# Moving the mean correction of the feed-forward output from VectorE to GpSimd, and reordering the work around the first tiles

## The chip, the cores and the metric

The kernel runs on one core of a Trainium2 chip. The metric is the device time of one execution in microseconds (us), lower is better. Times of a run are given beside a run of the kernel before on the same chip. The engines are TensorE (PE), VectorE (DVE), ScalarE (ACT), GpSimd (POOL) and the queue of SyncE (SP), which here only issues DMAs. Each engine executes its own list of instructions in order; the lists meet only at semaphores.

## What is computed

Two transformer layers on x of 4 x 256 tokens by 256 features, all in float32 accuracy:

```python
xn = _layernorm(x)
x = x + _L0_attn_ref(xn, ...) + _L0_ffn_ref(xn, ...)
xn = _layernorm(x)
x = x + _L1_attn_ref(xn, L1_attn_w_qkv, L1_attn_w_o) + _L1_ffn_ref(xn, L1_ffn_w_fc, L1_ffn_w_proj)

def bitlinear(x, w):            # _L1_ffn_ref: bitlinear, gelu, bitlinear
    xn = layer_norm(x)
    x_hat = absmax_quant(xn)    # keeps xn to within rounding
    w_hat = ternarize_weights(w)
    return einsum('bsd,od->bso', x_hat, w_hat)
```

Layer 0 is a small attention and a ternary linear layer. Layer 1 is an attention with 32 query heads and 4 key heads of 64, with rotary embedding (rope) and a causal softmax, and beside it a feed-forward block of width 1024 with ternary weights. In the second bitlinear the layer norm of the hidden row h is folded in behind the product: with m and r the mean and the reciprocal deviation of the row, and W the ternary weights, the row of the output is r*(h W) - r*m*(column sums of W). The first term is added by `ffn_add`, the second by `mean_part`.

## The kernel before

The order on each engine is written out by hand, and the stages overlap. Products of float32 accuracy are made of parts: an operand is stored as a high part (rounded for the matmul) and a low part (the rest), so that each block has a "hi" instruction on ACT and a "lo" instruction, on POOL for weights (`weight_hi` L450, `weight_lo` L602) and on DVE for activations. Weight parts are made in the 18 units of `W_UNITS` (10 of w_qkv, 8 of w_o), each 128x512; unit n's low part waits for the high part n.

**Start (0 to about 40 us).** Layer 0. For each of the four batches PE makes `ffn_0(b)` (L1044, 8 matmuls) and `attention_0(b)` (L1060, 2 matmuls, recorded as 4), and DVE adds the result to x (`add0`, L806) and makes statistics of the new x (`stats1`, L812). POOL turns the statistics into the factor of the layer norm (`batch_root`, L612: a power of 128x4 and a product of 128x2, behind which `nb_done` counts up). ACT writes the normalised rows (`normal1`, L464), PE turns them (`turn_tokens`, L1068), ACT takes the high part (`tokens_hi`, L472) and DVE the low part (`tokens_lo`, L831) of layer 1's input xT. On ACT the ternary signs of w_fc (`sign(1)`, L541) and the sum of absolute values of w_proj (L543) stand between unit 0 and units 1 and 2 of the weights' high parts; on POOL `batch_root(0)` stands between unit 0 and unit 1 of the low parts.

**Feed-forward (about 40 to 99 us).** Eight tiles t of 128 tokens, in ten steps. In step s PE does `hidden_T` of tile s-1 (L1116, 8 transposes), `fc` of tile s (L1097, 8 matmuls 128x512), in the first steps `turn_tokens`, `proj` of tile s-2 (L1125, 16 matmuls) and a projection (fill) of the attention to come, given by `FILLS_IN` (L229). ACT does `hidden_hi`, `gelu`, `tokens_hi` and copies of projected blocks (`raw`, L489). DVE does `hidden_stats` (L853), `hidden_lo` (L869), `hidden_factors` (L864) and `ffn_add` (L874): before the change the factors of tile s-2 stand right ahead of its add. POOL computes the reciprocal root of the tile (`tile_root`, L662), for which `hidden_factors` waits. `proj(t)` waits for `ffn_add(t-1)`, because both use bank 5. The fill of the keys, `("k", 0)`, waits for all four `add0` (L1166).

**Attention (about 95 us to the end).** 96 slots n, six to an iteration of 8 heads. A slot has the scores of one unit on PE, the maximum on DVE, the exponential on ACT, the normalising on DVE, the transposes on PE, their high and low parts on ACT and DVE, and the product with the values on PE. Beside the slots run the query and key projections of later iterations ("blocks", numbered n in order of `BLOCKS`): PE fills bank 6, ACT copies it to `raw[n%2]` (L489, waits until POOL's products of block n-2 are made), SP turns halves by four DMAs (`turn_halves`, L348), POOL makes five operations of 128x512 each (`rope_products` L640: L647, L649; `rope_sums` L651: L657, L658, L659), and SP places the result in qT or kT (`place_heads`, L359). On SP, `turn_halves(n+1)` stands ahead of `place_heads(n)`. Block 8 is the key block of batch 1 (eight DMAs); block 9 is the second half of iteration 3's queries and is first read by slot 21. After the rope of each block from 4 on, POOL makes two low parts of weights (L691). `mean_part(t)` (L936) stands on DVE in slots 6 to 13, one in each.

```python
def mean_part(t):
    dve.wait_ge(f_add, t + 1)
    part = x[:, t // 2, t % 2, :]
    dve.scalar_tensor_tensor(part, wcol[:, :], ffac[:, t, 4:5], part, ALU.mult, ALU.add).then_inc(f_mean, 1)
```

Of the kernel before, what the change touches and what calls it, by code (L numbers as in the profile page):

```python
# [10 lines left out]
ALU = mybir.AluOpType  # L11
ACT = mybir.ActivationFunctionType
AX = mybir.AxisListType

P = 128
# [50 lines left out]
def build(nc, seq, w_qkv0, w_out0, pm, w_ffn0, bias0, w_qkv1, w_o1, w_fc, w_proj, vec, const, out):  # L66
    with ExitStack() as ctx:
# [3 lines left out]
        def sem(name):  # L71
            return ctx.enter_context(nc.semaphore(name))
# [31 lines left out]
        def at(name, offset, shape, dt=F32):  # L104
            ends[0] = max(ends[0], offset + 4 * int(np.prod(shape[1:])))
            return nc.alloc_sbuf_tensor_at(name, shape, dt, offset=base + offset)
# [53 lines left out]
        pmT = at("pmT", 184 * K, [P, 2, 2, HC])  # L160
        ones_r = at("ones_r", 185 * K, [P, P], F32R)
        wcol = at("wcol", 186 * K, [P, DIM])
        abs_out = at("abs_out", 164 * K, [P, FF // P * DIM])
        assert base + ends[0] <= nc.sbuf_usable_end, (base, ends[0], nc.sbuf_usable_end)

# [11 lines left out]
        sum_in, sum_out, proj_sum, scaled = sem("sum_in"), sem("sum_out"), sem("proj_sum"), sem("scaled")  # L177
        tern0, tern_fc, tern_proj = sem("tern0"), sem("tern_fc"), sem("tern_proj")
        lo0_done = sem("lo0_done")
        tern_in, nb_done, ones_done, wcol_full, wcol_done, f_mean = (  # L180
            sem(n) for n in ("tern_in", "nb_done", "ones_done", "wcol_full", "wcol_done", "f_mean"))
        zeroed, blk_zero, blk_done = sem("zeroed"), sem("blk_zero"), sem("blk_done")
        gT_done, g_T = sem("gT_done"), sem("g_T")
        g_full, g_done, m_full, m_done = sem("g_full"), sem("g_done"), sem("m_full"), sem("m_done")
# [42 lines left out]
            return []  # L227

        FILLS_IN = {0: [("k", 0)], 1: [("q", 0, 0)], 3: [("q", 0, 1)], 4: [("v", 0)], 6: [("q", 1, 0)]}  # L229
        HI_IN = {0: 5, 1: 6, 2: 7, 3: 8, 4: 9, 5: 10, 6: 11, 7: 12}  # L230
        HI_IN_SLOT = {4: 13, 5: 14, 6: 15, 7: 16, 8: 17, 9: 18}
        WCOL_STEP = 5
        SLOTS_AT = {8: (0,), 9: (1,)}
# [163 lines left out]
        def _(act):  # L397
# [5 lines left out]
            def sign(n, w, out, done):  # L403

                act.wait_ge(tern_in, n + 1)
                nc.scalar.activation(out, w, ACT.Sign, bias=neg_magic[:, 0:1]).then_inc(done, 1)
# [35 lines left out]
            sign(0, nat_ffn0[:, :, :], ffn0T[:, :, :], tern0)  # L442
            act.wait_ge(ld["cst"], 16)
            nc.scalar.activation(ones_r[:, :], cst[:, C_ONE:C_ONE + P], ACT.Copy).then_inc(ones_done, 1)
            nc.scalar.activation(table_use[:, 0:1], table_use[:, 1:2], ACT.Gelu)
            act.wait_ge(p0_T, 1)
            nc.scalar.activation(probT0[0:2 * H, :], bank[4][0:2 * H, :], ACT.Copy).then_inc(p0_done, 1)
            act.wait_ge(m_full, 1)
            nc.scalar.activation(m0[0:2 * H, :], bank[7][0:2 * H, 0:DIM], ACT.Copy).then_inc(m_done, 1)
            def weight_hi(n):  # L450

                what, j = W_UNITS[n]
                if what == "woT":
                    act.wait_ge(ld["o"], 16)
                else:
                    act.wait_ge(ld_qkv[0 if j >= 8 else 1 + j // 4], 16)
                nat, hi, _ = unit_places(n)
                nc.scalar.activation(hi, nat, ACT.Copy).then_inc(w_hi, 1)

            def weights_hi(first, end):  # L460
                for n in range(first, end):
                    weight_hi(n)
# [67 lines left out]
            def slot(n):  # L530
# [6 lines left out]
                if n < N_UNITS:  # L537
                    empty(fills_at(n // UNITS, n % UNITS))

            weights_hi(0, 1)  # L540
            sign(1, nat_fc[:, :, :], fcT[:, :, :], tern_fc)  # L541
            act.wait_ge(ld["proj"], 16)
            nc.scalar.activation(abs_out[:, :], nat_proj[:, :, :].rearrange("p c n -> p (c n)"), ACT.Abs,  # L543
                                 accum_out=wsum[:, 2:3]).then_inc(proj_sum, 1)
            weights_hi(1, 3)
            normal1(0)
            tokens_hi(0)
            normal1(1)
# [29 lines left out]
        def _(pool):  # L578
# [29 lines left out]
            def weights_lo(first, end):  # L608
                for n in range(first, end):
                    weight_lo(n)  # L610
# [12 lines left out]
            for b in range(B):  # L623
# [1 line left out]
                at = slice(SEQ * b, SEQ * b + SEQ)  # L625
                pool.tensor_tensor(xT[1][:, :, at], yT_full[:, b, :].rearrange("p (k t) -> p k t", k=KC),
                                   xT[0][:, :, at].bitcast(F32), ALU.subtract).then_inc(lo0_done, 1)
            weights_lo(0, 1)
            batch_root(0)
            weights_lo(1, 3)  # L630
            batch_root(1)
            batch_root(2)
            made = [0]
# [28 lines left out]
            def tile_root(t):  # L662
                root(ffac[:, t:t + 1, 1:2], t + B + 3)

            weights_lo(3, 5)
            batch_root(3)
            pool.wait_ge(ld["rope"], 16)
            rope_products(0)
            tile_root(0)
            rope_sums(0)  # L670
            tile_root(1)
            weights_lo(5, 6)
            rope_products(1)
            tile_root(2)
            rope_sums(1)
            tile_root(3)
            weights_lo(6, 7)
            rope_products(2)
            tile_root(4)
            rope_sums(2)  # L680
            tile_root(5)
            weights_lo(7, 9)
            tile_root(6)
            rope_products(3)
            tile_root(7)
            rope_sums(3)
            weights_lo(9, 10)
            for n in range(4, len(BLOCKS)):
                rope_products(n)
                rope_sums(n)  # L690
                weights_lo(2 * n + 2, min(2 * n + 4, len(W_UNITS)))  # L691


        @block.vector
        def _(dve):
# [146 lines left out]
            stats1(0)  # L842
            add0(1)
            stats1(1)
            add0(2)
            add0(3)
            hidden_scale(0)
            tokens_lo(0)
            dve.wait_ge(sum_out, 3)
# [83 lines left out]
                dst = x[:, b, :, :]  # L933
                dve.tensor_tensor(dst, dst, bank[BANK_OUT][:, :].rearrange("p (e n) -> p e n", e=2), ALU.add).then_inc(out_added, 1)

            def mean_part(t):  # L936

                if t == 0:
                    dve.wait_ge(wcol_done, 1)
                dve.wait_ge(f_add, t + 1)  # L940
                part = x[:, t // 2, t % 2, :]
                dve.scalar_tensor_tensor(part, wcol[:, :], ffac[:, t, 4:5], part, ALU.mult, ALU.add).then_inc(f_mean, 1)

            def slot(n):
                if 6 <= n < 6 + TILES:
                    mean_part(n - 6)
                if n % (HKV * UNITS) == UNITS and n > HKV * UNITS:
                    add_out(n // (HKV * UNITS) - 1)
                if n < N_UNITS:
                    maxima(n)  # L950
                if 1 <= n < N_UNITS + 1:
                    normalise(n - 1)
                if 2 <= n < N_UNITS + 2:
                    probs_lo(n - 2)
                if group_at(n):
                    heads_lo(*group_at(n))
                if n < N_UNITS:
                    empty(fills_at(n // UNITS, n % UNITS))

            stats1(2)  # L960
            tokens_lo(1)
            stats1(3)
            rounded(nat_proj[:, :, :], winv[:, 2:3])
            hidden_scale(1)
            for step in range(1, STEPS):
                t = step - 1
                if t < TILES:
                    hidden_stats(t)
                    hidden_lo(t, 0)
                    hidden_lo(t, 1)  # L970
                if t >= 1:
                    hidden_factors(t - 1)
                    ffn_add(t - 1)
                if step in (1, 2):
                    tokens_lo(step + 1)
                    hidden_scale(step + 1)
                empty(FILLS_IN.get(step, ()))
                for n in SLOTS_AT.get(step, ()):
                    slot(n)
# [6 lines left out]
        def _(pe):  # L986
# [102 lines left out]
            ffn_0(2)  # L1089
            attention_0(2)  # L1090
            sum_up(2, bank[3][:, 0:1])
            ffn_0(3)
            attention_0(3)
            turn_tokens(0)


            def fc(t):  # L1097
# [264 lines left out]
```

## Time and profile before

| | |
|---|---|
| time, median of 3 runs | 393.33 us (391.79 to 395.29) |
| the profiled execution's own time | 391.79 us |
| its span in the trace | 390.0 us |
| busy share: PE, DVE, ACT, POOL | 94%, 80%, 65%, 71% |
| mean granted clock of PE | 0.987 |

The rows further down are from one profiled execution. Times are in us from the start of the span. A busy PE is not PE at its peak: matmuls are pipelined, and neighbouring ones overlap in the records. A POOL instruction also overlaps its successor by some 0.04 us, so that a run of 128x512 operations advances by about 1.25 us for each.

### The profile page before, as it was taken

How to read it: one execution, taken by the hardware profiler on the slowest of the kernel's cores; microseconds unless marked ns; L12 is line 12 of the kernel's file. 1: busy time of each engine (PE TensorE's matmuls, PEld its weight loads, DVE VectorE, ACT ScalarE, POOL GpSimd, SP SyncE). 2: the span in 40 equal slices, each digit the busy share in tenths (PEclk: the TensorE clock that was granted, in tenths of full speed). 3: DMA queues.
4: the chain of work that ended last, by engine and by line, in shares of the span. 5: the costliest groups of instructions: out<-in, count | busy, mean ns of one | idle time of the engine just before them, and what ended most of it. 6: DMA issues, size and time to landing. Idle time of an engine off the chain costs nothing.

```text
span 390.0 us, 8415 instructions
## 1 busy us (share of the span) xinstructions
PE 365.6 (94%) x2868; PEld 343.1 (88%) x2868; DVE 311.1 (80%) x683; ACT 251.7 (65%) x808; POOL 276.9 (71%) x234
## 2 busy tenths in 40 slices
PE   3998669999999999899999999999999999999995
PEld 1667559999988999799999999999999999998985
DVE  4978699887899878778777877887788879788882
ACT  1367485546787666667666667767666767667671
POOL 3438287876899997997779787776898777776000
PEclk9999689999999999999999999999999999999999
DMA  7996024303343336544444653343565443333300
GB/s 258 416 406 271 1 56 108 82 2 82 81 99 85 91 83 149 135 99 101 104 97 105 157 142 83 81 97 85 127 150 135 102 112 92 82 83 81 82 2 27
DMA packets 34219, 45.15 MB, mean 116 GB/s; under 512 B 5505, under 2 KB 25986, under 8 KB 33794
## 3 DMA queue, kind: packets, MB, share of 16 engines
q1 hardware_dynamic: 34032, 44.62, 42.7%
q8 instruction: 23, 0.38, 0.4%
q14 instruction: 18, 0.15, 0.1%
q10 hardware_dynamic: 146, 0.00, 0.0%
HBM read 13.14 MB, written 1.05 MB: 36 GB/s over the span
## 4 chain that ended last, share of the span: by engine, by line
PE 71%; POOL 12%; DVE 7%; SPq 3%; DMA 3%; ACT 2%; issue 2%; POOLq 0%
PE bank L1263 14%; PE bank L1226 11%; PE bank L989 11%; PE bank L1283 10%; PE bank L1176 10%; PE bank L1111 4%; PE bank L1135 3%; PE bank L1229 3%; POOL woT_lo L606 2%; POOL rope_a L658 2%; DMA wq0T<-in_L_attn_w_qkv_dram 2%; POOL split_lo L659 2%; POOL split_hi L657 2%; POOL rope_b L649 2%; POOL rope_a L647 2%
## 5 line engine op out<-in xcount | busy, mean ns | idle before, releaser
L514 ACT ACTIVATE bank<-bank,neg_max 128x256 f32<-128x256 f32 (+1 forms) x256 | 101.2, 397 | 9.3 <-DVE neg_max L899 9.3
L523 ACT ACTIVATE probT_hi<-bank 128x512 fp32r<-128x512 f32 x96 | 57.6, 600 | 71.5 <-PE bank L989 71.5
L899 DVE TENSOR_REDUCE neg_max<-bank 128x2 f32<-128x512 f32 (+1 forms) x96 | 65.9, 686 | 29.4 <-PE bank L1229 29.2
L1263 PE MATMUL bank<-probT_hi,v 128*128 128x256 f32 x384 | 76.4, 295 | 0.6 <-DVE oT_lo L927 0.6
L649 POOL TENSOR_TENSOR rope_b<-turned,cst 128x512 f32<-128x512 f32 x36 | 47.0, 1304 | 42.3 <-DMA turned<-raw 42.2
L1226 PE MATMUL bank<-kT,qT 128*128 128x256 f32 (+1 forms) x512 | 73.4, 276 | 1.4 <-DMA qT<-split_lo 1.4
L915 DVE TENSOR_TENSOR prob<-bank,rsum 128x512 f32<-128x512 f32 x96 | 66.3, 691 | 3.3
L1226 PEld LDWEIGHTS bank<-kT,qT 128*128 128x128 f32 x512 | 66.5, 191 | 1.6 <-DMA qT<-split_lo 1.6
L921 DVE TENSOR_TENSOR probT_lo<-bank,probT_hi 128x512 fp32r<-128x512 f32 x96 | 65.3, 680 | 0.5 <-ACT probT_hi L523 0.4
L1263 PEld LDWEIGHTS bank<-probT_hi,v 128*128 128x128 f32 x384 | 58.6, 189 | 3.5 <-issue 2.2
L989 PE MATMUL bank<-cst,prob 128*128 128x128 f32 x384 | 57.9, 273 | 2.7 <-DVE prob L915 2.7
L1263 PE MATMUL bank<-probT_lo,v 128*128 128x256 f32 x192 | 54.1, 282 | 0.0
L514 ACT ACTIVATION_READ_ACCUMULATOR bank<-bank,neg_max 128x1 f32 x256 | 53.6, 209 | 0.0
L989 PEld LDWEIGHTS bank<-cst,prob 128*128 128x128 f32 x384 | 45.7, 141 | 5.9 <-DVE prob L915 3.6
L659 POOL TENSOR_TENSOR split_lo<-rope_a,split_hi 128x512 fp32r<-128x512 f32 x36 | 46.3, 1286 | 2.8
L657 POOL TENSOR_TENSOR split_hi<-rope_a,rope_b 128x512 fp32r<-128x512 f32 x36 | 46.3, 1286 | 2.5
L658 POOL TENSOR_TENSOR rope_a<-rope_a,rope_b 128x512 f32<-128x512 f32 x36 | 47.0, 1306 | 0.0
L647 POOL TENSOR_TENSOR rope_a<-raw,cst 128x512 f32<-128x512 f32 x36 | 46.4, 1288 | 0.0
L927 DVE TENSOR_TENSOR oT_lo<-bank,oT_hi 128x256 fp32r<-128x256 f32 x64 | 27.1, 424 | 17.7 <-ACT oT_hi L528 17.4
L1263 PEld LDWEIGHTS bank<-probT_lo,v 128*128 128x128 f32 x192 | 36.3, 189 | 0.0
L1229 PE MATMUL bank<-mask_b,ident_b 128*128 128x256 bf16 (+1 forms) x96 | 30.6, 319 | 0.0
L1176 PE MATMUL bank<-xT_hi,qkvT_hi 128*128 128x256 f32 x144 | 30.4, 293 | 0.0
(154 smaller groups left out, 736.6 us busy)
## 6 DMA issues: line engine op xcount, KB each, us to landing
turned<-raw SPq DMA_DIRECT2D x144, 64.0 KB, 2.0
qT<-split_hi SPq DMA_DIRECT2D x64, 128.0 KB, 2.4
qT<-split_lo SPq DMA_DIRECT2D x64, 128.0 KB, 2.4
wq0T<-in_L_attn_w_qkv_dram SPq DMA_DIRECT2D x4, 512.0 KB, 8.3
wout<-in_L_attn_w_out_dram SPq DMA_DIRECT2D x4, 512.0 KB, 13.1
nat_qkv<-in_L_attn_w_qkv_dram SPq DMA_DIRECT2D x2, 1024.0 KB, 20.7
nat_o<-in_L_attn_w_o_dram SPq DMA_DIRECT2D x1, 2048.0 KB, 21.3
kT<-split_hi SPq DMA_DIRECT2D x16, 128.0 KB, 2.4
```

The source lines that it names most:

```text
L514: ins = nc.scalar.activation(own, own, ACT.Exp, bias=neg_max[it % 2][:, first + j:first + j + 1], accum_out=sums[it % 2][:, first + j:firs ...
L523: nc.scalar.activation(probT[0][:, n % 4, :], bank[2 + n % 2][:, :], ACT.Copy).then_inc(t_hi, 1)
L647: pool.tensor_tensor(a, whole, cos, ALU.mult)
L649: own_done(pool.tensor_tensor(z, half, sin, ALU.mult))
L658: own_done(pool.tensor_tensor(a, a, z, ALU.add))
L899: dve.tensor_reduce(neg_max[n // UNITS % 2][:, unit_columns(n % UNITS)], score_bank(n)[:, :].rearrange("p (h k) -> p h k", h=heads), AX.X, ...
L915: dve.tensor_tensor(a, e, share, ALU.mult).then_inc(s_norm, 1)
L921: dve.tensor_tensor(lo, bank[2 + n % 2][:, :], hi.bitcast(F32), ALU.subtract).then_inc(t_lo, 1)
L989: ins = pe.transpose(ps[:, P * j:P * j + P], a, ident)
L1176: ins = pe.matmul(bank[place][:, SEQ * j:SEQ * j + SEQ], qkvT[w][:, k, at:at + P], xT[s][:, k, SEQ * b:SEQ * b + SEQ], start=i == 0, stop= ...
L1226: pe.matmul(ps[:, keys * j:keys * j + keys], qT[it % 2][:, h + j, P * c:P * c + P], kT[b % 2][:, g, s, 0:keys], start=j == 0 and s == 0, s ...
L1263: ins = pe.matmul(group_bank(), v[b % 2][:, DH * z:DH * z + P], p, start=m == 0, stop=m == last)
```

## The change

`mean_part` goes from DVE's slots 6 to 13 to POOL, one behind each of the blocks 4 to 11, and becomes two instructions with a temporary `mcol` and a wait for each. Low parts of weights move on POOL: units 0 and 1 stand ahead of `batch_root(0)`, units 3 and 4 behind `batch_root(3)`, and units 6 to 8 behind the rope of block 3; the loop then starts with unit 9 instead of 10. The tile roots move up by one place among the ropes. On ACT, `sign(1)` and the sum over w_proj stand ahead of all high parts of weights, the load of the Gelu table stands behind them, and later high parts come one step later (`HI_IN`). On DVE, `add0(2)` goes from ahead of `hidden_scale(0)` to ahead of `stats1(2)`, `add0(3)` behind `tokens_lo(1)`, and `hidden_factors` of a tile comes a step earlier, right behind its `hidden_lo`, with `ffn_add` behind `tokens_lo` and `hidden_scale`. On PE, `turn_tokens(0)` goes ahead of `ffn_0(3)`.

```diff
-        HI_IN = {0: 5, 1: 6, 2: 7, 3: 8, 4: 9, 5: 10, 6: 11, 7: 12}
+        HI_IN = {0: 4, 1: 5, 2: 6, 3: 7, 4: 8, 5: 9, 6: 10, 7: 12}
...
-            nc.scalar.activation(table_use[:, 0:1], table_use[:, 1:2], ACT.Gelu)
             act.wait_ge(p0_T, 1)
...
             nc.scalar.activation(m0[0:2 * H, :], bank[7][0:2 * H, 0:DIM], ACT.Copy).then_inc(m_done, 1)
+            sign(1, nat_fc[:, :, :], fcT[:, :, :], tern_fc)
+            act.wait_ge(ld["proj"], 16)
+            nc.scalar.activation(abs_out[:, :], nat_proj[:, :, :].rearrange("p c n -> p (c n)"), ACT.Abs,
+                                 accum_out=wsum[:, 2:3]).then_inc(proj_sum, 1)
...
-            weights_hi(0, 1)
-            sign(1, nat_fc[:, :, :], fcT[:, :, :], tern_fc)
-            act.wait_ge(ld["proj"], 16)
-            nc.scalar.activation(abs_out[:, :], nat_proj[:, :, :].rearrange("p c n -> p (c n)"), ACT.Abs,
-                                 accum_out=wsum[:, 2:3]).then_inc(proj_sum, 1)
-            weights_hi(1, 3)
+            nc.scalar.activation(table_use[:, 0:1], table_use[:, 1:2], ACT.Gelu)
+            weights_hi(0, 3)
...
-            weights_lo(0, 1)
+            weights_lo(0, 2)
             batch_root(0)
-            weights_lo(1, 3)
+            weights_lo(2, 3)
             batch_root(1)
             batch_root(2)
...
+            def mean_part(t):
+
+                if t == 0:
+                    pool.wait_ge(wcol_done, 1)
+                pool.wait_ge(f_add, t + 1)
+                pool.tensor_tensor(mcol[:, :], wcol[:, :], ffac[:, t, 4:5].to_broadcast([P, DIM]), ALU.mult).then_inc(mean_made, 1)
+                pool.wait_ge(mean_made, t + 1)
+                part = x[:, t // 2, t % 2, :]
+                pool.tensor_tensor(part, part, mcol[:, :], ALU.add).then_inc(f_mean, 1)
+                pool.wait_ge(f_mean, t + 1)
+
-            weights_lo(3, 5)
             batch_root(3)
+            weights_lo(3, 4)
+            tile_root(0)
+            weights_lo(4, 5)
             pool.wait_ge(ld["rope"], 16)
             rope_products(0)
-            tile_root(0)
+            tile_root(1)
             rope_sums(0)
-            tile_root(1)
+            tile_root(2)
+            rope_products(1)
+            tile_root(3)
+            rope_sums(1)
+            tile_root(4)
+            rope_products(2)
+            tile_root(5)
+            rope_sums(2)
             weights_lo(5, 6)
-            rope_products(1)
-            tile_root(2)
-            rope_sums(1)
-            tile_root(3)
-            weights_lo(6, 7)
-            rope_products(2)
-            tile_root(4)
-            rope_sums(2)
-            tile_root(5)
-            weights_lo(7, 9)
             tile_root(6)
             rope_products(3)
             tile_root(7)
             rope_sums(3)
-            weights_lo(9, 10)
+            weights_lo(6, 9)
             for n in range(4, len(BLOCKS)):
                 rope_products(n)
                 rope_sums(n)
-                weights_lo(2 * n + 2, min(2 * n + 4, len(W_UNITS)))
+                weights_lo(2 * n + 1, min(2 * n + 3, len(W_UNITS)))
+                if n - 4 < TILES:
+                    mean_part(n - 4)
...
             stats1(1)
-            add0(2)
-            add0(3)
             hidden_scale(0)
             tokens_lo(0)
...
             def slot(n):
-                if 6 <= n < 6 + TILES:
-                    mean_part(n - 6)
...
+            add0(2)
             stats1(2)
             tokens_lo(1)
+            add0(3)
             stats1(3)
...
-                if t >= 1:
-                    hidden_factors(t - 1)
-                    ffn_add(t - 1)
+                hidden_factors(t)
                 if step in (1, 2):
                     tokens_lo(step + 1)
                     hidden_scale(step + 1)
+                if t >= 1:
+                    ffn_add(t - 1)
...
             sum_up(2, bank[3][:, 0:1])
+            turn_tokens(0)
             ffn_0(3)
             attention_0(3)
-            turn_tokens(0)
```

## Rows read from the trace of the kernel before

**Rows 1.** The page, granted PE clock in 40 slices of 9.75 us, in tenths.

```profile
PEclk9999689999999999999999999999999999999999
```

**Rows 2.** Windows: length, then busy us (instructions) of PE, PEld, DVE, ACT, POOL, clock, DMA.

```profile
92.00:160.00 68.00, 64.61 (x537) 62.17 (x536) 57.98 (x118) 47.11 (x162) 61.81 (x49) 1.00 0.43 101
160.00:350.00 190.00, 190.00 (x1602) 185.31 (x1600) 152.36 (x306) 131.48 (x471) 152.00 (x121) 1.00 0.46 108
```

**Rows 3.** Waits of PE, 28 to 62 us: us in total, times, longest.

```profile
PE bank L989 <- DVE hT_lo L871: 3.8, 1, 3.8
PE bank L1111 <- DVE xT_lo L837: 3.4, 1, 3.4
```

**Rows 4.** Waits of PE, 92 to 160 us.

```profile
PE bank L1226 <- DMA qT<-split_lo: 1.4, 1, 1.4
PE bank L989 <- DVE prob L915: 1.4, 2, 0.8
```

**Rows 5.** The chain that ended last, in order of time: start, us, what; 94 to 160 us.

```profile
98.69 1.25 POOL qkvT_lo L606
...
110.38 1.29 POOL rope_a L647
...
138.88 1.23 POOL rope_a L647
...
144.04 1.31 POOL split_lo L659
...
156.12 2.40 DMA qT<-split_lo
158.57 1.11 PE bank L1226 x8
```

**Rows 6.** Timeline of ACT, around the start and around the second table load.

```profile
34.90 1.14 ACT L458 ACTIVATE qkvT_hi<-nat_qkv 128x512 fp32r<-128x512 f32 x2
36.35 1.09 ACT L468 ACTIVATE y<-x,tok 128x256 f32<-128x256 f32 x2 [0.31 <-POOL tok L616]
...
91.40 1.28 ACT L563 ACT_TABLE_LOAD   x1
92.70 0.20 ACT L563 ACTIVATE table_use<-table_use 128x1 f32<-128x1 f32 x1
```

**Rows 7.** Timeline of POOL, 35 to 37 us.

```profile
35.03 1.01 POOL L592 TENSOR_TENSOR tok<-tok,neg_half 128x4 f32<-128x4 f32 x1 [1.60 <-DVE tok L706]
36.12 0.19 POOL L616 TENSOR_TENSOR tok<-tok 128x2 f32<-128x2 f32 x1
```

**Rows 8.** Timeline of DVE, 38 to 42 us.

```profile
38.96 1.28 DVE L809 TENSOR_TENSOR x<-x,bank 128x512 f32<-128x512 f32 x2
...
40.68 0.74 DVE L837 TENSOR_TENSOR xT_lo<-bank,xT_hi 128x256 fp32r<-128x256 f32 x2
```

**Rows 9.** The chain that ended last, 29 to 67 us.

```profile
29.32 2.10 PE bank L1057 x16
31.42 0.88 PE bank L1064 x4
...
41.57 3.76 PE bank L1111 x8
...
56.69 1.94 PE bank L989 x8
...
64.34 1.86 PE bank L1111 x8
66.20 1.90 PE bank L1135 x16
```

**Rows 10.** Groups by line, DVE's `mean_part`: count, busy us, mean ns, idle before.

```profile
L942 DVE SCALAR_TENSOR_TENSOR x<-wcol,ffac,x 128x256 f32<-128x256 f32 x8 | 6.9, 868 | 0.0
```

**Rows 11.** Timeline of POOL and SP around block 9.

```profile
150.52 1.29 POOL L659 TENSOR_TENSOR split_lo<-rope_a,split_hi 128x512 fp32r<-128x512 f32 x1
154.10 0.65 SPq L377 DMA_DIRECT2D qT<-split_hi  x1
```

More of the change, by code:

```diff
@@ L162, in build @@
         wcol = at("wcol", 186 * K, [P, DIM])
+        mcol = at("mcol", 187 * K, [P, DIM])
         abs_out = at("abs_out", 164 * K, [P, FF // P * DIM])
@@ L179, in build @@
         lo0_done = sem("lo0_done")
-        tern_in, nb_done, ones_done, wcol_full, wcol_done, f_mean = (
-            sem(n) for n in ("tern_in", "nb_done", "ones_done", "wcol_full", "wcol_done", "f_mean"))
+        tern_in, nb_done, ones_done, wcol_full, wcol_done, f_mean, mean_made = (
+            sem(n) for n in ("tern_in", "nb_done", "ones_done", "wcol_full", "wcol_done", "f_mean", "mean_made"))
         zeroed, blk_zero, blk_done = sem("zeroed"), sem("blk_zero"), sem("blk_done")
@@ L934, in add_out @@
                 dve.tensor_tensor(dst, dst, bank[BANK_OUT][:, :].rearrange("p (e n) -> p e n", e=2), ALU.add).then_inc(out_added, 1)
[L936 to L942, printed above, removed]
             def slot(n):
-                if 6 <= n < 6 + TILES:
-                    mean_part(n - 6)
                 if n % (HKV * UNITS) == UNITS and n > HKV * UNITS:
```

## The prediction

> **What bounds the kernel now.** I read the page first, then the windows, PE's waits, the chain of waits, and last the timelines of single engines. From 160 to 350 us PE is busy all the time [rows 2]: what comes late at 160 us stays late to the end, and what comes early there is kept. Ahead of that are two stages with other limits. Up to 62 us PE waits twice for DVE, 3.4 and 3.8 us [rows 3], and its granted clock falls in the fifth and sixth slice [rows 1], to the lower of its levels, 1.2 GHz: the first `fc` takes 3.76 us, one at 64 us 1.86 us [rows 9]. From 92 to 160 us PE idles 3.4 us of 68 [rows 2]; 1.4 of them are slot 21's wait for the queries of block 9, and 1.4 the wait for DVE's probabilities [rows 4]. In this stage the chain runs on POOL without a gap from 98.69 to 145.35 us, then over SP and a DMA to slot 21's scores at 158.57 [rows 5]. So POOL and PE are both full there, and POOL is the one that ends last. I judge each edit by two questions: does it delay `fc(0)`, and does it lengthen POOL's list up to block 9?
>
> **The start.** On ACT `sign(1)` waits for DVE's rounding of w_fc anyway, so that its earlier place gains nothing, and unit 0's high part only loses an idle hole. Behind the sum over w_proj ACT is free at 34.9 [rows 6]. Now come the table load (1.28 and some 0.1 for the dummy) and three high parts at 0.55 each (1.14 for two [rows 6]): 37.0, 37.5 and 38.0. POOL's unit 0 can start at 37.0 and takes 1.25, unit 1 ends at 39.5, and only then comes `batch_root(0)`, 1.3 us [rows 7]: 40.85 where it was 36.31, +4.5. The normalised rows take 1.1 [rows 6], the turning some 0.8, `tokens_hi` 0.7, `tokens_lo` 0.74 [rows 8]: 44.3. Before, `tokens_lo(0)` stood 1.28 us behind `add0(2)` and `add0(3)` and ended at 41.4 [rows 8]; so 1.3 to 1.8 of the 4.5 are given back, and +2.9 is left. PE now waits for those rows ahead of `ffn_0(3)`, to 42.0, and then has the turning, 1.05 of `ffn_0(3)` and 0.88 of `attention_0(3)` [rows 9] behind it. At the lower clock, in which PE was behind its idle time before, these are 3.9 and end at 46.2, at full clock at 44.7. `fc(0)` follows, but by then the clock can be back, so that it takes 1.9 and not 3.8: its end moves from 45.3 to about 48.2, +2.9.
>
> Next, the fill of the keys waits for all four `add0`, and `add0(3)` is now behind `tokens_lo(1)`; it comes later, but PE has nothing else in that time. From the end of `fc(0)` to `hidden_T(1)` it was 11.4 us (45.33 to 56.69 [rows 9]), over DVE's list up to `hidden_lo(0)`. With one add of 0.64 [rows 8] in it this is 12.0, or up to 1.5 less where POOL now idles beside DVE: `hidden_T(1)` begins at 58.7 to 60.3, +2.0 to +3.6. Then one more queue: `hidden_factors(1)` needs `tile_root(1)`, which on POOL is behind unit 4 and the products of block 0; unit 4's high part on ACT is behind `sign(2)`. Laid out by the same durations this high part ends near 62, the low part at 63.2, two products and a root at 66.4, and behind it DVE still has `tokens_lo(3)`, `hidden_scale(3)` and `ffn_add(0)`: an estimated 68.6 to 69.5. `proj(1)` waits for that, and stood at 66.20 [rows 9]: +2.4 to +3.3. From there PE is full as before. **The start costs 3.0 us** (bounds 1.3 and 4.5: without the clock and the tile root's wait, and with the whole delay of `batch_root(0)`).
>
> At one point a rule was weighed. The second table load of this trace starts at 91.40 for 1.28 and the next instruction at 92.70 [rows 6]: nothing comes on top. The Trainium skill (ScalarE: Activation LUTs, What ACT_TABLE_LOAD costs) puts a drain of 1.38 us on each switch, 2.66 in all. By that the start would be an estimated 1.4 us worse, 4.4; by the trace it is 3.0, and the trace decides.
>
> **POOL up to block 9.** Between the rope of block 3 and the end of block 9, POOL had 9 low parts and 6 ropes. It now has 12 low parts (units 6 to 17; three were moved behind block 3), 6 ropes and 5 mean parts. A low part is 1.25 [rows 5], a rope 6.47 (138.88 to 145.35 [rows 5]). The trace has no POOL product of 128x256. 128x2 takes 0.19 [rows 7] and 128x512 1.29 [rows 11]; the width in the middle lies near 0.74, and with some 0.08 for each wait on the own result (36.04 to 36.12 [rows 7]) a mean part is 1.64. Its bounds are 0.55 (two at 0.19) and 2.74 (two at 1.29). I take 1.64. In sum 12 x 1.25 + 6 x 6.47 + 5 x 1.64 = 62.0 from the end of block 3's rope, at 98.69 before. Before it was 151.8 - 98.7 = 53.1 (block 9's last operation is at 150.52 [rows 11]). In that were 1.5 of waiting for block 4's turned halves (98.69 to 110.38 is 11.7 for three low parts and one rope, 10.2), now filled by low parts, and some 1.6 of contention: 110.38 to 138.88 is 28.5 [rows 5], where three ropes and six low parts are 26.9. So block 9 is 8.9 us later than before, beside the start's shift. SP began to place it at 154.10 [rows 11], 2.3 behind POOL, because it had the key block's eight DMAs and the next turning ahead of it; these 2.3 are used up first. **This stage costs 8.9 - 2.3 = 6.6 us** (1.2 to 12 by the bounds of a mean part, five times -1.09 or +1.1). The way to slot 21 is the same, and slot 21 moves from 158.57 to about 168. On the way ACT stands at `raw` of blocks 9 and 10, whose buffers wait for POOL's products of blocks 7 and 8 (about 3 and 8 us late), with the softmax queued behind; these waits lie within the same 6.6. Behind slot 21 three mean parts are left. A block with one is 6.47 + 1.64 = 8.1 on POOL; PE asks for one in 7.85 (190 us for 121 instructions, five to a block [rows 2]). They cost at most 0.8 more, and I count nothing, as placed blocks then wait for PE again.
>
> **What it gives back.** DVE loses 8 instructions of 0.87 mean, 6.9 us [rows 10]. PE waited 2.0 us for other engines than the DMA in this stage [rows 2, 4]; while POOL ends last, that is worth nothing. Their contention with POOL is counted above. The other edits (tile roots one place up, high parts a step later) move work that PE does not wait for after 66 us: the fill of slot 3 needs unit 6, done near 103 (98.69 + 3.0 + 1.25), some 3 us ahead of it.
>
> Another rule bears on the mean part: the Trainium skill (GPSIMD Engine Reference, Performance versus the Vector engine) has 4497 ns for a product of 2048 columns, an estimated 0.56 us for 256. Then a mean part would be 1.28 and the stage cost 4.8 instead of 6.6.
>
> **Sum.** 3.0 + 6.6 = 9.6 us on the profiled execution's own 391.8: 401.4. That execution is the fastest of the three; their median is 1.5 above it, and the same sum there is 402.9. I say 402. A measurement of this kernel can tell about 1%, 4 us, from no change.
>
> **Rivals.** *Only the start counts* (0.06): POOL takes the mean parts in its waits for turned halves, of which it has many, though nearly all behind 152 us; the trace's chain speaks against it. Price 3.0: 395. *Only POOL counts* (0.13): the start catches up, since `batch_root(0)` had slack or PE's clock stays high: 398.5. *The clock falls in the new waits* (0.15): if ACT's two stops and slot 21's wait make PE idle for 3 us at once, it goes on at half speed as at 56.69 [rows 9], 1.5 to 2 us each, and a mean part is nearer its upper bound: 407. *DVE sets the pace* (0.05), the one on the other side: both waits of the start are DVE's [rows 3], and from 92 to 160 us DVE is busy 58.0 of 68 [rows 2]. If its queue and not POOL's ends last, the adds moved behind `tokens_lo(0)` give up to 1.8 and the mean parts 2.0: 391.8 - 3.8 = 388. It decides from the point where the low parts don't hold `batch_root(0)` beyond 38 us and block 9 leaves POOL within 2.3 us of 151.8; my sums miss both by over 2. My forecast has 0.61.
>
> **Range.** 396 to 407.5 holds the forecast's terms with the smaller and the larger mean part and the second and third case. It leaves out 395 and 388. Slower by over 1%: 0.89 (the forecast, the second and the third case); within 1%: 0.06; faster by over 1%: 0.05.
>
> **What would show it.** Right: POOL's `nb_done` product for batch 0 at 40.9, `fc(0)` ending near 48, a wait of PE for `ffn_add(0)` near 68, block 3's rope ending near 101.6, POOL's two `mcol` instructions near 0.74 each, ropes back at 6.47 with no stretched one, the chain on POOL to about 163, slot 21 near 168, and no idle PE from there to 355. Wrong: a PE that waits for nothing on the way from 100 to 168, mean parts under 0.6 in all, or POOL waiting for turned halves before block 9.

## The result and the profile after

| | before | after |
|---|---|---|
| median | 394.31 us (391.79 to 395.69, 4 runs) | 406.90 us (406.72 to 408.85, 4 runs) |
| span of the profiled execution | 390.0 us | 405.0 us |
| mean granted clock of PE | 0.987 | 0.971 |

The ratio is 1.0343, with a 95% interval of 1.0301 to 1.0386: slower, as forecast, but by 13.5 us of 393 where I had 8.7 in the predicted time and 9.6 in its sum. The medians of the table differ by 12.6. Of the two traces' spans the difference is 15.0 us, since the kernel before was profiled in its fastest execution, and it can be read off at three places of PE's timeline. Slot 0 begins at 101.18 us and not 94.64: the start costs 6.5. Slot 21 begins at 170.93 and not 158.57, 12.4 later: 5.8 more. Slot 24 begins at 182.47 and not 167.49, 15.0 later: 2.6 more. From there nothing is added or given back.

The same views as before, first PE's waits in the start (28 to 100 us), in us in total, times, longest:

```profile
PE bank L992 <- ACT y L473: 6.6, 1, 6.6
PE bank L1138 <- DVE x L888: 3.7, 1, 3.7
PE bank L1179 <- DVE x L822: 2.9, 1, 2.9
```

The reader compares them with [rows 3]: the old wait for `hidden_lo(0)` is gone, and three new ones stand there. The first is PE ahead of `ffn_0(3)` for the rows of batch 0; the third is the keys' fill behind `add0(3)`; the second, which I had near 68 us without a length, is `proj(1)` behind `ffn_add(0)`. ACT's timeline shows the first one's cause (start, us, line, what, idle before):

```profile
35.02 1.28 ACT L545 ACT_TABLE_LOAD   x1
36.31 0.20 ACT L545 ACTIVATE table_use<-table_use 128x1 f32<-128x1 f32 x1
36.42 1.65 ACT L463 ACTIVATE qkvT_hi<-nat_qkv 128x512 fp32r<-128x512 f32 x3
40.87 1.09 ACT L473 ACTIVATE y<-x,tok 128x256 f32<-128x256 f32 x2 [2.80 <-POOL tok L617]
```

The rows of batch 0 begin at 40.87 where [rows 6] have 36.35: forecast 40.9. The table load costs 1.28 and nothing behind it, as in the kernel before. DVE's timeline around the first add of the feed-forward:

```profile
62.94 1.29 DVE L882 TENSOR_TENSOR hT_lo<-bank,hT_hi 128x512 fp32r<-128x512 f32 x2 [0.69 <-ACT hT_hi L508]
66.86 0.28 DVE L877 TENSOR_SCALAR ffac<-ffac,wscale 128x1 f32<-128x1 f32 x1 [2.64 <-POOL ffac L593]
...
67.96 0.15 DVE L840 RECIPROCAL tok<-tok 128x2 f32<-128x2 f32 x1
68.15 1.16 DVE L841 TENSOR_TENSOR tok<-tok 128x2 f32<-128x2 f32 x1
69.34 1.30 DVE L842 SCALAR_TENSOR_TENSOR ffac<-tok,wscale 128x2 f32<-128x2 f32 x1
70.57 0.47 DVE L888 SCALAR_TENSOR_TENSOR x<-bank,ffac,x 128x256 f32<-128x256 f32 x1
```

The second line is the wait for `tile_root(1)`, 2.64 us; POOL's timeline says what it was behind:

```profile
62.42 1.30 POOL L607 TENSOR_TENSOR qkvT_lo<-nat_qkv,qkvT_hi 128x512 fp32r<-128x512 f32 x1 [4.54 <-ACT qkvT_hi L463]
...
66.27 0.55 POOL L593 TENSOR_TENSOR ffac<-ffac,neg_half 128x1 f32<-128x1 f32 x1
66.79 1.27 POOL L658 TENSOR_TENSOR split_hi<-rope_a,rope_b 128x512 fp32r<-128x512 f32 x1
68.03 1.26 POOL L659 TENSOR_TENSOR rope_a<-rope_a,rope_b 128x512 f32<-128x512 f32 x1
69.37 1.26 POOL L660 TENSOR_TENSOR split_lo<-rope_a,split_hi 128x512 fp32r<-128x512 f32 x1
```

The two DVE operations at 68.15 and 69.34 write two numbers per partition each and take 1.16 and 1.30 us. Both read two SBUF operands, and they end at 69.31 and 70.64, as POOL's operations beside them do (69.29 and 70.63). The reciprocal at 67.96 reads one and takes 0.15 beside an operation of the same size. With no 128x512 operation of POOL beside them, the two take 0.16 and 0.22, as a trace further down shows. That is 2.1 us on the path to `ffn_add(0)`.

The stage of POOL, in the chain that ended last (start, us, what):

```profile
105.25 2.47 POOL qkvT_lo L607 x2
107.72 1.24 POOL woT_lo L607
...
117.90 0.57 POOL mcol L671
118.55 0.74 POOL x L674
119.37 1.28 POOL rope_a L648
...
165.18 1.28 POOL split_lo L660
166.48 0.65 SPq L378
...
168.51 2.37 DMA qT<-split_lo
170.93 1.97 PE bank L1229 x8
```

The chain leaves POOL at 166.5 and no longer at 145.35 with 8.8 us on SP's queue behind it [rows 5]: block 9 itself is now what slot 21 waits for. From the end of block 3 at 105.25 to 166.46 it is 61.2 us, forecast 62.0. The two mean instructions, in the groups by line (count, busy, mean ns, idle before):

```profile
L674 POOL TENSOR_TENSOR x<-x,mcol 128x256 f32<-128x256 f32 x8 | 5.9, 735 | 0.6
L671 POOL TENSOR_TENSOR mcol<-wcol,ffac 128x256 f32<-128x256 f32 x8 | 4.9, 613 | 0.0
```

A part takes 1.50 us with its waits (117.86 to 119.37), not 1.64, because the product whose second operand is one number per partition is 0.12 shorter than the sum of two full operands. Ropes take 6.5 again, and no POOL operation is stretched. PE's waits from 100 to 180 us:

```profile
PE bank L1229 <- DMA qT<-split_lo: 3.2, 1, 3.2
PE bank L1266 <- DVE probT_lo L932: 2.4, 1, 2.4
```

The second stands at 144.8 us, and ACT's timeline and the page's row of the granted clock (40 slices of 10.1 us) go with it:

```profile
142.94 0.60 ACT L494 ACTIVATE raw<-bank 128x512 f32<-128x512 f32 x1 [4.87 <-POOL rope_b L650]
...
PEclk9998699899999989879999999999999999999999
```

ACT stood 4.87 us at `raw` with the softmax behind it, which the prediction had, and the clock fell a first time behind this wait (the 8 in the fifteenth slice). It added nothing to the time of slot 21, which waits for block 9: the kernel with tile root 1 first, further down, has the full clock from 140 to 150 us and the same 5.8 us in this stage.

And the windows around slot 21 (length, busy us of PE, PEld, DVE, ACT, POOL, granted clock, DMA):

```profile
170.00:171.00 1.00, 0.07 (x1) 0.07 (x1) 0.00 (x0) 0.00 (x0) 0.92 (x2) 0.50 0.67 154
...
174.00:175.00 1.00, 1.00 (x6) 1.00 (x6) 0.97 (x4) 0.76 (x3) 0.92 (x3) 0.50 0.00 0
175.00:176.00 1.00, 1.00 (x7) 1.00 (x6) 0.56 (x1) 1.00 (x7) 0.92 (x2) 0.50 0.30 72
176.00:177.00 1.00, 1.00 (x8) 1.00 (x7) 0.00 (x0) 0.43 (x3) 1.00 (x1) 0.68 0.85 193
```

PE waits 3.2 us, restarts at 1.2 GHz (0.50 of 2.4) and is back at full clock only after 176 us. The slot and its fill run at half speed for these 5 us: slot 22 begins 5.6 us behind slot 21 where it was 3.05. This is the third term of 2.6 us.

### The profile page after: what moved, and what is told of

Its sections match the earlier page's. It is cut to its first block, busy times and chain, and to the rows that moved or that the text cites. A ratio compares the mean times of both kernels' runs of the same rounds, so it can differ in the third digit from the quotient of the medians.

```text
span 405.0 us, 8415 instructions
## 1 busy us (share of the span) xinstructions
PE 369.5 (91%) x2852; PEld 347.6 (86%) x2868; DVE 303.5 (75%) x675; ACT 251.1 (62%) x808; POOL 285.9 (71%) x250
## 3 DMA queue, kind: packets, MB, share of 16 engines
HBM read 13.14 MB, written 1.05 MB: 35 GB/s over the span
## 4 chain that ended last, share of the span: by engine, by line
PE 66%; POOL 18%; DVE 6%; ACT 3%; issue 3%; DMA 3%; SPq 1%; POOLq 0%
PE bank L1266 14%; PE bank L1229 11%; PE bank L992 10%; PE bank L1286 10%; PE bank L1179 9%; PE bank L1138 3%; POOL woT_lo L607 2%; PE bank L1114 2%; POOL split_lo L660 2%; POOL split_hi L658 2%; POOL rope_b L650 2%; POOL rope_a L659 2%; POOL qkvT_lo L607 2%; PE bank L1232 2%; POOL rope_a L648 2%
## 5 line engine op out<-in xcount | busy, mean ns | idle before, releaser
L1229 PE MATMUL bank<-kT,qT 128*128 128x256 f32 (+1 forms) x512 | 75.1, 280 | 3.2 <-DMA qT<-split_lo 3.2
L1229 PEld LDWEIGHTS bank<-kT,qT 128*128 128x128 f32 x512 | 68.3, 196 | 3.4 <-DMA qT<-split_lo 3.4
L926 DVE TENSOR_TENSOR prob<-bank,rsum 128x512 f32<-128x512 f32 x96 | 66.4, 691 | 3.3
L992 PEld LDWEIGHTS bank<-cst,prob 128*128 128x128 f32 x384 | 46.6, 143 | 5.1 <-DVE prob L926 2.6
L494 ACT ACTIVATE raw<-bank 128x512 f32<-128x512 f32 x36 | 21.8, 606 | 28.5 <-PE bank L1179 20.0
```

The lines of the kernel that those rows point to most:

```text
L926: dve.tensor_tensor(a, e, share, ALU.mult).then_inc(s_norm, 1)
L992: ins = pe.transpose(ps[:, P * j:P * j + P], a, ident)
L1229: pe.matmul(ps[:, keys * j:keys * j + keys], qT[it % 2][:, h + j, P * c:P * c + P], kT[b % 2][:, g, s, 0:keys], start=j == 0 and s == 0, s ...
```

## The experiments

All kernels have the same work up to ACT's `sign(1)`. In seven of the 13 traces that begins at 30.9 to 31.1 us, in six 1.1 to 1.9 later: there the 24 matmuls of `g_products` take 6.9 to 7.4 us and not 5.4. So I compare places in a trace with this taken off ("net"), and times by their ratio. The net places are those of one trace for each kernel; the last column and the ratio (as a share of 393 us) differ by up to 1.5 us.

| kernel | ratio (95%) | slot 0, net | slot 21, net | end of span, net |
|---|---|---|---|---|
| before | 1 | 94.6 | 158.6 | 390.0 |
| after | 1.0343 (1.0301 to 1.0386) | +6.5 | +12.4 | +15.0 |
| means only | 1.0171 (1.0141 to 1.0200) | 0.0 | +4.2 | +7.2 |
| after, means back | 1.0242 (1.0197 to 1.0287) | +6.9 | +8.0 | +9.7 |
| after, start back | 1.0251 (1.0205 to 1.0298) | +1.3 | +7.1 | +8.8 |
| after, factors back | 1.0212 (1.0162 to 1.0261) | +1.3 | +7.1 | +8.7 |
| after, tile root 1 first | 1.0287 (1.0239 to 1.0335) | +2.3 | +8.1 | +11.1 |
| after, batch root first | 1.0328 (1.0299 to 1.0357) | +3.8 | +9.7 | +12.4 |
| after, root first and factors back | 1.0188 (1.0143 to 1.0233) | -0.3 | +5.4 | +8.2 |
| after, start and factors back | 1.0106 (1.0084 to 1.0128) | -3.0 | +3.7 | +5.3 |
| before, late means on POOL | 0.9972 (0.9946 to 0.9997) | 0.0 | -1.6 | -1.6 |
| before, batch root 3 first | 0.9931 (0.9902 to 0.9960) | -2.5 | -2.6 | -2.6 |
| before, both | 0.9912 (0.9876 to 0.9947) | -2.5 | -4.3 | -4.3 |

**Means only.** The kernel before, with `mean_part` on POOL as in the change:

```diff
+                if 4 <= n < 4 + TILES:
+                    mean_part(n - 4)
...
-                if 6 <= n < 6 + TILES:
-                    mean_part(n - 6)
```

> The kernel before with one part of the change: the mean parts leave VectorE's slots 6 to 13 and stand on GpSimd behind blocks 4 to 11, with the weights, the start and everything else as before. Theory (GpSimd's list up to block 9 is what ends last): five mean parts of 1.50 us, less 1.6 of contention that is gone, less 2.3 of slack on the queue of SyncE: slot 21 begins 3.6 us later, at about 162, and the time is 395.4, or up to 398 if PE idles long enough at slot 21 for its clock to fall. Rival (VectorE sets the pace of the slots): 389 to 391, faster by the 2 us in which PE waited for it.

399.23 us median, above the 398 that was the expected upper end. Slot 21 is 4.2 late, near the 3.6 expected, and the fall of the clock behind it costs 3.0 more; the windows of this kernel show it from 162 to 168 us:

```profile
162.00:164.00 2.00, 1.22 (x6) 1.22 (x6) 0.00 (x0) 0.00 (x0) 2.00 (x2) 0.59 0.54 129
164.00:166.00 2.00, 2.00 (x10) 1.80 (x10) 0.75 (x2) 0.00 (x0) 1.92 (x3) 0.50 0.13 33
```

DVE as the pace of the slots is ruled out: it was relieved of 6.9 us and the kernel became 1.7% slower.

**Means back.** The changed kernel with `mean_part` on DVE again.

```diff
-                if n - 4 < TILES:
-                    mean_part(n - 4)
...
+                if 6 <= n < 6 + TILES:
+                    mean_part(n - 6)
```

> The changed kernel with the mean parts back on VectorE in slots 6 to 13, all else as changed. Theory: what is left is the start's 6.6 us, since the three moved low parts of weights (3.75) are taken up by the wait for block 4's halves (1.5) and the slack of SyncE's queue (2.3): slot 21 near 165.2, no fall of the clock there, 398.4. Rival (the mean parts on GpSimd cost nothing, the later weights do the harm): 405 to 407.

401.79 us, where 398.4 was expected. Slot 21 is 8.0 late, of which 6.9 are the start: the moved low parts cost 1.1 and not nothing, and the clock falls here too, for another 1.7, which I had excluded. The rival with means at no cost is out: against the changed kernel slot 21 comes 4.4 earlier.

**Start back.** The changed kernel with the start of the one before.

```diff
+            nc.scalar.activation(table_use[:, 0:1], table_use[:, 1:2], ACT.Gelu)
...
-            sign(1, nat_fc[:, :, :], fcT[:, :, :], tern_fc)
...
-            nc.scalar.activation(table_use[:, 0:1], table_use[:, 1:2], ACT.Gelu)
-            weights_hi(0, 3)
+            weights_hi(0, 1)
+            sign(1, nat_fc[:, :, :], fcT[:, :, :], tern_fc)
...
+            weights_hi(1, 3)
...
-            weights_lo(0, 2)
+            weights_lo(0, 1)
             batch_root(0)
-            weights_lo(2, 3)
+            weights_lo(1, 3)
...
+            add0(2)
+            add0(3)
...
-            add0(2)
...
-            add0(3)
...
-            turn_tokens(0)
             ffn_0(3)
             attention_0(3)
+            turn_tokens(0)
```

The sum over `w_proj` moves with the signs.

> The changed kernel with the start as before: the order of ScalarE, the first low parts and batch roots on GpSimd, the adds on VectorE and the first turning on PE undone; mean parts, tile roots, factors and later weights stay as changed. Theory: the 6.6 us of the start go (the fill of the second query half begins at 68 and not at 74.5), the rest stays: 400.2, of it 5.8 up to slot 21 and 2.6 of half clock behind it. Rival (the start's delay is hidden behind GpSimd's list, which ends last anyway): 404 to 407.

402.55 us, where 400.2 was expected. Against the changed kernel slot 0 comes 5.2 us earlier and slot 21 5.3, so the start is not hidden behind POOL's list. `hidden_T(1)` begins 2.4 net ahead of the kernel before, and still slot 0 is 1.3 behind: PE waits 3.4 us for `ffn_add(0)` also here. So the delay that I had given to the start as a whole had a part that doesn't hang on its order.

**Factors back.** One edit on DVE undone:

```diff
                 if t < TILES:
                     hidden_stats(t)
                     hidden_lo(t, 0)
                     hidden_lo(t, 1)
-                    hidden_factors(t)
+                if t >= 1:
+                    hidden_factors(t - 1)
+                    ffn_add(t - 1)
                 if step in (1, 2):
                     tokens_lo(step + 1)
                     hidden_scale(step + 1)
-                if t >= 1:
-                    ffn_add(t - 1)
```

> The changed kernel with one edit undone on VectorE: the factors of a tile stand again a step later, right ahead of its add, and the add ahead of the turned tokens and their scale. Theory (the start's delay is doubled because the first add of the feed-forward waits behind the factors of tile 1, which wait for GpSimd): PE's wait of 3.7 us for that add goes, and with it 1.4 us of half clock: the second query fill begins at about 70 and not 74.5, the time is 402. Rival (the late batch root alone makes the 6.6): 406 to 407, with the fill still near 74.

400.21 us, better than the 402 expected. The wait for `ffn_add(0)` is gone, and slot 0 comes 5.2 us earlier. DVE's timeline, to be held against that of the changed kernel:

```profile
62.78 1.29 DVE L882 TENSOR_TENSOR hT_lo<-bank,hT_hi 128x512 fp32r<-128x512 f32 x2 [1.12 <-ACT hT_hi L508]
63.99 0.26 DVE L877 TENSOR_SCALAR ffac<-ffac,wscale 128x1 f32<-128x1 f32 x1
64.29 0.21 DVE L878 TENSOR_SCALAR ffac<-ffac,fmv 128x1 f32<-128x1 f32 x1
64.42 0.47 DVE L888 SCALAR_TENSOR_TENSOR x<-bank,ffac,x 128x256 f32<-128x256 f32 x1
```

The add runs at 64.42 and not at 70.57. The late batch root and everything else in the start stand in this kernel, and cost 1.3 us together, with the gain of `batch_root(3)` (further down) already taken off.

**Tile root 1 first.** The changed kernel with one line moved on POOL:

```diff
             tile_root(0)
+            tile_root(1)
             weights_lo(4, 5)
             pool.wait_ge(ld["rope"], 16)
             rope_products(0)
-            tile_root(1)
```

> The changed kernel with one line moved on GpSimd: tile_root(1) ahead of unit 4's low part and the products of block 0. Theory (what made PE wait 3.7 us for the first add of the feed-forward is that the factors of tile 1 stand behind unit 4 on GpSimd, whose high part stands behind the signs of w_proj on ScalarE): VectorE no longer waits 2.6 us for these factors, PE starts proj(1) 2.6 to 3.7 us earlier, at full clock, and slot 0 begins at 96 to 97.5 and not 101.2; time 401 to 403. Rival (it is the contention of two small operations on VectorE, 2.2 us, that makes the wait): proj(1) moves by less than 2 us, 405 to 407.

404.61 us; `proj(1)` begins 3.0 earlier net, slot 0 at 96.9 net, 4.2 earlier. The wait of DVE for the root is gone, one of the two small operations is still stretched (1.33), and PE waits 0.8 and not 3.7 us. So the wait for the root is the larger part, contention the smaller; the time is above the 401 to 403 expected, as slot 21 again starts at half clock and costs 3.0.

**Batch root first, and both.**

```diff
-            weights_lo(0, 2)
             batch_root(0)
-            weights_lo(2, 3)
+            weights_lo(0, 3)
```

> The changed kernel with one edit on GpSimd: batch_root(0) stands ahead of the low parts of weight units 0 to 2 and not behind two of them. Theory (the late batch root shifts the whole start): the rows of batch 0 can be written at 38.1 and not 40.9, all that follows on ScalarE moves with it, and the time falls by 2.8 to 404. Rival (the delay that counts is only that of the factors of tile 1, and it takes up any gain ahead of it): 406 to 407.

405.97 us, above the 404 expected, with a ratio whose interval overlaps that of the changed kernel: the times do not tell theory and rival apart. The trace does. Its `g_products` are 1.5 us late, and net of that `fc(0)` begins 2.9 earlier and slot 0 2.7, which the rival excludes. With factors back as well:

> The changed kernel with batch_root(0) ahead of the low parts and the factors a step later, both together. Theory (the start's delay has two parts, one of 1.1 us from the late batch root and the add behind it, one of 5.4 from the factors, and the order of the rest of the start is harmless): slot 0 begins 6.5 to 8 us earlier than in the changed kernel, level with the kernel before or up to 1.5 ahead of it; GpSimd's list and the half clock behind slot 21 stay, 5.8 and 1.5 to 3: 398 to 400. Rival (there is a third delay, such as the keys' fill behind the fourth add): slot 0 stays at 95.5 or later, 400 to 402.

400.47 us, slot 0 at 94.3 net, level with the kernel before. These are the two large delays of the start, 6.8 us together, but not all of it: with the whole start back too (next) slot 0 is at 91.6. The rest of the start's order costs 2.7 us, not taken apart here, and `batch_root(3)` gives about as much back. Beside factors alone the second edit gives 1.6 at slot 0 and 1.7 at slot 21, but by the end of the span only 0.5, since here half clock behind slot 21 costs 2.8, there 1.6.

**Start and factors back.** What is left of the change are the means, the weights' and roots' order on POOL, ACT's later high parts and `batch_root(3)` ahead of unit 3.

> The changed kernel with the start as before and the factors a step later as before: the mean parts on GpSimd, the moved weights, the moved tile roots and batch_root(3) ahead of unit 3 stay. Theory: the start is now ahead of the kernel before by 2.4 us or more, as batch_root(3) no longer stands behind unit 3 and VectorE's list up to tile 0 is free of contention; behind it come 5.8 up to slot 21 and 1.5 to 3 of half clock: 397 to 399. Rival (GpSimd's list up to block 9 doesn't move with the start): 400 to 403.

397.29 us, as expected: slot 0 is 3.0 ahead of the kernel before, and slot 21 is 3.7 behind it. A part of the change helps, and POOL's list takes it and more.

**Batch root 3 first.** That part alone, on the kernel before:

```diff
-            weights_lo(3, 5)
             batch_root(3)
+            weights_lo(3, 5)
```

> The kernel before with two lines exchanged on GpSimd: batch_root(3) ahead of the low parts of units 3 and 4. Theory: GpSimd idles while VectorE makes the scale and statistics ahead of tile 0, so that two small operations on VectorE take 0.2 and not 1.1 us each, and the low part of 2.2 us no longer stands in the way; PE begins hidden_T(1) at 54.3 and not 56.7, and all behind it, GpSimd's blocks too, comes 2.4 us earlier: 389.4. Rival (the gain is lost in the wait for GpSimd's later list, which is as long as before): 391 to 393.

390.57 us, 0.9931 of the kernel before (0.9902 to 0.9960), where 389.4 was expected. DVE's timeline ahead of tile 0:

```profile
51.05 1.28 DVE L760 TENSOR_SCALAR nat_proj<-nat_proj,winv 128x2048 f32<-128x2048 f32 x1
52.24 0.16 DVE L827 RECIPROCAL tok<-tok 128x2 f32<-128x2 f32 x1
52.44 0.16 DVE L828 TENSOR_TENSOR tok<-tok 128x2 f32<-128x2 f32 x1
52.63 0.22 DVE L829 SCALAR_TENSOR_TENSOR ffac<-tok,wscale 128x2 f32<-128x2 f32 x1
```

In the kernel before these stood beside POOL's low parts of units 3 and 4 (49.90 to 53.35):

```profile
51.07 1.05 DVE L828 TENSOR_TENSOR tok<-tok 128x2 f32<-128x2 f32 x1
52.16 1.21 DVE L829 SCALAR_TENSOR_TENSOR ffac<-tok,wscale 128x2 f32<-128x2 f32 x1
```

The two operations become 1.9 us shorter by exchanging two lines on another engine, and `hidden_T(1)` begins 2.4 earlier, net. POOL isn't idle beside them: the power of `batch_root(3)`, 128x4, runs from 51.22 to 53.20, and they are not stretched by it. PE's clock is in the gain too: ahead of `hidden_T(1)` PE now waits 1.35 us and not 3.79, and its eight transposes take 1.23 us at full clock and not 1.94 at about half. How the 2.5 us at slot 0 divide between the two is not shown.

**Late means.** The kernel before with `mean_part` on POOL behind blocks 10 to 17, not 4 to 11.

> The kernel before with the mean parts on GpSimd, but behind blocks 10 to 17, where it waits for turned halves in any case, and not behind 4 to 11. Theory (the place and not the engine is what costs): 1.6 us of contention leave GpSimd's list up to block 9, slot 21 begins at 157.2 and not 158.6, and the parts are hidden behind: 389.5 to 390.5. Rival (each mean part on GpSimd costs its 1.50 us wherever it stands, as a block then takes 8.0 us and PE asks for one in 7.85): 393 to 398.

392.13 us, 0.9972 of the kernel before (0.9946 to 0.9997): below the rival's 393 to 398, but above the 389.5 to 390.5 expected. In the trace, net, slot 21 comes 1.6 earlier as expected, and the parts cost nothing seen. POOL's timeline, first part and the next block:

```profile
153.93 1.29 POOL L650 TENSOR_TENSOR rope_b<-turned,cst 128x512 f32<-128x512 f32 x1 [2.33 <-DMA turned<-raw]
...
159.10 0.62 POOL L671 TENSOR_TENSOR mcol<-wcol,ffac 128x256 f32<-128x256 f32 x1
159.80 0.74 POOL L674 TENSOR_TENSOR x<-x,mcol 128x256 f32<-128x256 f32 x1
160.62 1.28 POOL L648 TENSOR_TENSOR rope_a<-raw,cst 128x512 f32<-128x512 f32 x1
```

The same move that costs 1.7% behind block 4 costs nothing behind block 10, and gains about 2 us at most. Engine and instructions are the same.

**Both on the kernel before.**

> The kernel before with both edits that gained alone: batch_root(3) ahead of units 3 and 4 on GpSimd, and the mean parts on GpSimd behind blocks 10 to 17. Theory (the two act in different places, the start and GpSimd's list up to block 9, and PE is full behind both): the gains add up, 2.6 and 1.6 us, 387 to 388 on the fastest executions. Rival (once PE is 2.6 us earlier, the slack of SyncE's queue ahead of block 9 takes up the second gain): no better than batch_root(3) alone, 389.

389.56 us median, ratio 0.9912 (0.9876 to 0.9947). Net, the two gains add up, 2.5 at slot 0 and 1.8 more at slot 21. It is the fastest version here by its median; its interval overlaps that of batch root 3 alone, so that the rival is excluded by the trace and not by the times.

## Why the prediction went as it did

The sum had 9.6 us, the traces 15.0: the start 3.5 more than its term, POOL's stage 0.8 less, and 2.6 in a place that had no term.

**POOL is what ends last up to block 9: right.** The list from block 3 to block 9 took 61.2 us (62.0 forecast), and the stage cost 5.8 (6.6); the term was 0.8 too large, nearly all by the mean part, 1.50 for 1.64, five times. Moving the parts behind block 10 took the cost away, and the parts behind block 4, with nothing else changed, made it (+4.2). The prediction's estimate of 1.28 us for the part goes by 4497 ns for a product; in the Trainium skill (GPSIMD Engine Reference, Performance versus the Vector engine) they are those of a sum of 2048 columns. Here the sum of 128x256 took 0.735 us and the product 0.613, both above the 0.56 estimated from that figure.

**The late batch root: right.** `nb_done` came at 40.84 (40.85), the first `fc` was followed by its gelu at 48.67 (48.2). By the traces it is worth 2.7 us in the changed kernel, and 1.6 with the factors back.

**The start's sum: too small, 3.0 for 6.5, and beyond its own bound of 4.5.** The steps up to `hidden_T(1)` came out, if a little early (58.28; 58.7 to 60.3). The step that failed is the last one, `proj(1)` behind `ffn_add(0)`, which I had at 68.6 to 69.5 and +2.4 to +3.3. It began at 71.19, +5.0. The factors came at 66.86 (66.4), so the wait for the root was sized well. Behind it DVE needed 4.2 us to the end of the add, where I had 2.2 to 3.1: two small operations of `hidden_scale(3)` took 2.5 us, not 0.4. I had reckoned with contention for tile 0 and had none here, though POOL's sums of block 0 follow right behind the root in my own layout. And `proj(1)` then ran at half clock, 3.5 us for 2.1, after 3.7 us of waiting, and the sum had no term for that. With the factors back the start costs 1.3.

**Nothing lost behind slot 21: wrong, 2.6 us.** This was the third rival, with its price (1.5 to 2) but with a chance of 0.15. That its 407 us is the measured time is luck: it had the mean parts near their upper bound, and they were below 1.64, while the start cost 3.5 more than it had. I had worked out that slot 21 would come late for want of block 9, and [rows 9] show that `hidden_T(1)` runs at half speed after 3.8 us of idling; the fall of the clock should have gone into the sum. All nine kernels in which slot 21 came over 3 us late waited 1.9 to 3.2 us there, went on at half clock and paid 1.6 to 3.0 us in the slots behind; what they paid doesn't go by the length of the wait (1.6 after 3.2 us, 3.0 after 2.5). The three in which slot 21 came earlier than before waited 0.8 to 1.3 us at full clock and paid nothing.

**The gains: right at nothing**, with one exception, `batch_root(3)` ahead of unit 3, worth 2.5 us to the kernel before. The start's sum has up to 1.5 us of it, as POOL idling beside DVE, but I did not see it as a gain that stands by itself. In the changed kernel it hides part of the damage: by that figure the result would have been worse without it, which was not run.

## What to carry to other kernels

Before an operation goes to an engine because that engine is less busy, follow the chain of waits: an engine that is 71% busy overall may have no gap at all in one stage, and the same operation is free ten blocks later. When factors are computed early, ask which queue their input stands in; an in-order engine that waits for them holds back everything behind, here the one add that TensorE needed. A new wait of TensorE may have to be paid twice, once as the wait and once as the time at half clock behind it (1.4 us in `proj(1)`, 1.6 to 3.0 behind slot 21, after waits of 1.9 to 3.7 us). It is not always so. In the changed kernel PE waits 2.9 us for `add0(3)` up to 52.0 us, and the windows (as above) have the full clock:

```profile
50.00:55.00 5.00, 2.99 (x23) 2.95 (x24) 4.28 (x14) 1.77 (x5) 1.11 (x1) 1.00 0.00 0
```

So such a wait belongs in the range of a forecast, with both outcomes.

## What was not expected of the hardware

A VectorE operation on two numbers per partition that reads two SBUF operands takes 0.16 to 0.22 us by itself and 1.05 to 1.30 beside POOL's 128x512 operations; where it is stretched, it ends with POOL's operation. By the Trainium skill (SBUF — State Buffer, Who interferes with whom) a VectorE instruction with two SBUF inputs contends with a GpSimd instruction that reads SBUF, and contention is an exclusive lock. The traces agree for the 128x512 operations; beside the 128x4 power of `batch_root(3)` the same two took 0.16 and 0.22. The cost doesn't shrink with the operand: two such operations cost 2.1 us in the changed kernel.

A POOL product of 128x256 with a broadcast operand takes 0.613 us, one with two full operands 0.735.

The 24 matmuls of `g_products` behind the first load take 5.4 us in seven of the traces and 6.9 to 7.4 in six. In one of the six (batch root first) the granted clock was 0.50 from 12 to 14 us and the matmuls ran at half speed in part; in the others it was full, as in the seven. What makes the difference there was not tried; how much of the kernel before's spread of 391.79 to 395.69 us is due to it stays open.
